# A two-layer graph kernel: GpSimd's reports of landed gathers in the first sweep, three quads late and with subtraction

**Profiler page.** How to read it: one execution, slowest core, us unless ns; L and a number is a source line. 1 busy time by engine, 2 the same in 40 slices (tenths; PEclk the granted TensorE clock), 3 DMA queues, 4 the chain that set the end, 5 groups by cost and what they waited for, 6 DMA issues and landing times. The chain is left out here.

```text
span 5954.0 us, 73916 instructions
## 1 busy us (share of the span) xinstructions
PE 3650.6 (61%) x15077; PEld 2428.4 (41%) x15078; DVE 3069.5 (52%) x6656; ACT 1484.3 (25%) x6132; POOL 3619.3 (61%) x3589
## 2 busy tenths in 40 slices
PE   5888887777778787749999999832112222221222
PEld 3666666666666666524444445621000000000000
DVE  7655555555555555589999999861111111111112
ACT  2222222222222222256666664520000000000000
POOL 3666666666666666525555554017777777777777
PEclk9998989999999999969999999865555555555555
DMA  7443434333333333323333333141111111111112
GB/s 122 122 118 109 116 110 114 110 113 111 111 113 111 113 112 111 108 89 112 109 111 109 111 110 87 29 69 39 40 40 40 40 40 40 40 40 40 40 40 59
DMA packets 618643, 505.61 MB, mean 85 GB/s; under 512 B 433544, under 2 KB 446882, under 8 KB 618183
## 3 DMA queue, kind: packets, MB, share of 16 engines
q1 hardware_dynamic: 431914, 254.52, 16.0%
q0 software_dynamic: 101184, 130.04, 9.8%
q10 hardware_dynamic: 85341, 118.99, 5.9%
HBM read 374.02 MB, written 128.35 MB: 84 GB/s over the span
## 5 line engine op out<-in xcount | busy, mean ns | idle before, releaser
L1535 POOL DMA_INDIRECT BR<-g2D,mS x1564 | 1479.2, 946 | 703.3 <-issue 694.4
L586 POOL DMA_INDIRECT BR<-hD,AL x1308 | 1245.4, 952 | 767.5 <-issue 328.9
L1562 PE MATMUL PS<-BR,ZR 128*128 x1664 | 389.5, 339 | 1551.4 <-SPq L1512 1515.6
L616 PE MATMUL PS<-Wz,BR 128*128 128x264 f32 x3328 | 1116.2, 419 | 129.4 <-issue 91.5
L679 DVE SCALAR_TENSOR_TENSOR PS<-PS,a 128x528 f32<-128x528 f32 x832 | 596.0, 716 | 1098.3 <-PE PS L617 1084.7
L1577 DVE TENSOR_TENSOR ZR<-PS,ZR 128x512 bf16<-128x512 f32 x416 | 286.9, 691 | 1610.7 <-PE PS L1562 1610.3
L617 PE MATMUL PS<-BR 128*128 x3328 | 1084.7, 410 | 0.0
L940 PE MATMUL PS<-BR,ZR 128*128 128x329 f32 x3328 | 1028.5, 469 | 26.9 <-POOL BR L926 20.9
L1562 PEld LDWEIGHTS PS<-BR,ZR 128*128 128x128 bf16 x1664 | 173.1, 104 | 1767.8 <-SPq L1512 1563.2
L926 POOL TENSOR_TENSOR BR<-ZR,BR 128x768 f32<-128x768 f32 x416 | 615.5, 1480 | 417.7 <-ACT BR L912 415.8
L954 DVE TENSOR_TENSOR BR<-BR,PS 128x329 f32 x1664 | 813.5, 489 | 20.3 <-PE PS L940 13.7
(11 more groups left out here) (280 smaller groups left out, 2327.5 us busy)
## 6 DMA issues: line engine op xcount, KB each, us to landing
zD<-ZR ACTq DMA_DIRECT2D x416, 256.0 KB, 2.1
ZR<-zD SPq DMA_DIRECT2D x416, 256.0 KB, 2.6
BR<-relD SPq DMA_DIRECT2D x105, 512.0 KB
ZR<-ea SPq DMA_DIRECT2D x1664, 32.0 KB
BR<-g2D,mS POOLq DMA_INDIRECT x1564, 2.4
BR<-hD,AL POOLq DMA_INDIRECT x1308
AL<-hD SPq DMA_DIRECT2D x28, 224.0 KB, 2.6
BR<-hD,lmS POOLq DMA_INDIRECT x256
```

What stands on the lines that cost most here:

```text
L586: Q.indirect_dma_start(HT[:, (t % G) * F:(t % G) * F + F], None, hD, bass.IndirectOffsetOnAxis(at_src, 0)).then_inc(hs[q % 16], 16)
L616: P.matmul(m, zo1[:, p % 2, (j % 2) * 128:(j % 2) * 128 + 128], Wz, start=True, stop=False)
L1535: Q.indirect_dma_start(ring3[:, j * 192:j * 192 + 192], None, g2D, bass.IndirectOffsetOnAxis(mS[:, (j // 16) % 4, j % 16:j % 16 + 1], 0)). ...
L1562: ins = P.matmul(sums, oh3[:, (j // 4) % ONES, j % 4, :], rows, start=False, stop=False, skip_group_check=True)
```

**Old kernel.**

| what | value |
|---|---|
| time, median of 3 | 5958.88 us (5958.56 to 5962.59) |
| profiled execution, span | 5954.0 us |
| POOL (GpSimd) busy | 3619.3 us, 61% |
| PE (TensorE matmul) busy | 3650.6 us, 61% |
| DVE (VectorE) busy | 3069.5 us, 52% |
| ACT (ScalarE) busy | 1484.3 us, 25% |
| first sweep's gathers | 256 + 1308 |
| ScalarE's row copies waiting on the reports | 1084.7 us over the sweep |

**Computes.**

```python
h = relu(layernorm(x))
x_l, x_r = h @ W_l + b_l, h @ W_r + b_r            # 4 heads x 64
# self loops are added: ea of node n = mean of its edges' ea
m = leaky_relu(x_l[src] + x_r[dst] + ea @ W_e, 0.2)
alpha = softmax over the edges of each dst of (m . att)
out = mean over heads of segment_sum(x_l[src] * alpha, dst) + bias
x = x + relu(gamma * (out - mu) * rsqrt(var + eps) + beta)
h = relu(layernorm(x))
x = x + segment_mean(h[src], dst) @ w_l.T + b + h @ w_r.T
```

**Modification.** GpSimd used to issue eight gathers and then wait for both of their quads and report them. Now it issues a quad and then waits for the quad three before it and reports that. The sixteen semaphores were waited on at growing values; now they are waited on at 64 and GpSimd subtracts 64 from four of them once in four quads. Three waits against a register's value clamp it at 1 first, in a register of their own.

```diff
-    hs, landed = sems("hs", 16), nc.alloc_semaphore("landed")
+    h1, landed = sems("h1", 16), nc.alloc_semaphore("landed")
...
+    held = {e: e.alloc_register(f"held{n}") for n, e in (("a", A), ("p", P), ("s", S))}
+
+    def bounded(eng, reg, top):
+
+        eng.reg_alu(held[eng], reg, 1, ALU.max)
+        return eng.snap(held[eng], min_val=1, max_val=top)
...
+    LATER = 3
+
     def gather_sources():
 
+        def report(q):
+            Q.wait_ge(h1[q % 16], 64).then_inc(landed, 1)
+            if q % 4 == 3:
+                Q.inc_swdge_sem(h1[q % 16 - 3:q % 16 + 1], [64] * 4, mode="sub")
+
+        last = NG3 // 4
         for t in range(NG3):
             q = t // 4
...
             Q.indirect_dma_start(HT[:, (t % G) * F:(t % G) * F + F], None, hD, bass.IndirectOffsetOnAxis(at_src, 0)
-                                 ).then_inc(hs[q % 16], 16)
-            if t % 8 == 7 or t == NG3 - 1:
-                for done in range(q - t % 8 // 4, q + 1):
-                    Q.wait_ge(hs[done % 16], 64 * (done // 16 + 1)).then_inc(landed, 1)
+                                 ).then_inc(h1[q % 16], 16)
+            if t % 4 == 3 and q >= LATER:
+                report(q - LATER)
+        for q in range(last - LATER, last):
+            report(q)
         close(hf)
...
-                        A.wait_ge(landed, A.snap(needs[q], min_val=1, max_val=NG3 // 4))
+                        A.wait_ge(landed, bounded(A, needs[q], NG3 // 4))
...
-                    P.wait_ge(flushed, P.snap(gate[8 + j // 8], min_val=1, max_val=50 - BANKS))
+                    P.wait_ge(flushed, bounded(P, gate[8 + j // 8], 50 - BANKS))
...
-                    P.wait_ge(landed3, P.snap(gate[j // 8], min_val=1, max_val=NG3 // 4))
+                    P.wait_ge(landed3, bounded(P, gate[j // 8], NG3 // 4))
...
-        A.wait_ge(placed, A.snap(ends_r[g % 16], min_val=1, max_val=NS // 4))
+        A.wait_ge(placed, bounded(A, ends_r[g % 16], NS // 4))
```

More of the change, by code:

```diff
@@ L493, in build @@
     NQ = G // 4
-    hs, landed = sems("hs", 16), nc.alloc_semaphore("landed")
+    h1, landed = sems("h1", 16), nc.alloc_semaphore("landed")
+    assert [q.num for q in h1] == list(range(h1[0].num, h1[0].num + 16))
     es, st, mr, mb, mf = flows("es", 8), flows("st", 8), flows("mr", 4), flows("mb", 2), flows("mf", 2)
```

**Predicted.** TensorE was taken to bound the first sweep: 1890 us for 1664 slots plus about 100 for issue, 1990 us, 380 less than about 2370. Predicted: 5,579 us, range 5,505 to 5,690.

**After the run.** The edit saved 7.1% of the run time.

| | before | after |
|---|---|---|
| median, same chip | 5960.74 us (5958.56 to 5969.84, 4 runs) | 5542.37 us (5539.14 to 5543.78, 4 runs) |
| ratio | 1 | 0.9295, 95% interval 0.9282 to 0.9308 |
| profiled execution, span | 5954.0 us | 5541.3 us |

The account below looks back on a forecast made before the run.

Parts of the forecast that it names:

- the stops: First sweep: GpSimd stops 2.27 us after each eight gathers, its sequencer awaiting the last landing; late reports should remove this.
- the pace of the third sweep: First sweep's 1540 gathers would run at the third sweep's 1.253 us each: 1930 us, 440 less.
- TensorE as the limit at 1990 us: First sweep: 1664 slots at 1.135 us make 1890 us; idle time for issue adds about 100.
- The slack in the window of tokens: First sweep: late report leaves two of six quads, about 10 us, which should carry ScalarE's loads of registers.
- The cost of the added instructions: Extra register operation per quad, on waiting engines, costs nothing visible; third sweep's 0.26 us subtractions open no visible gap.
- The way to a slower end: First sweep: each quad, not every second, pays about 2.25 us; 391 x 7.25 = 2835 us, about 6,425 us; slower 0.02.

**Why the prediction was right, and where its sum was off.**

- **Main cause.** The prediction said that the time sits in the stops: GpSimd's sequencer waited after each eight gathers until the newest of them had landed, and the engine stood still for 2.27 us. That is what the change removed, and it is the cause of the gain: GpSimd's idle time between the first and the last gather of the first sweep fell from 935.1 to 499.3 us. With the late reports and the clamped registers, but the semaphores counted as before, the kernel took 5537.9 us against 5948.4 of the kernel before on the same chip; with the subtraction and the clamped registers, but the reports as before, it took 5963.1; with each quad (four gathers) reported straight after its gathers, so that twice as many stops arise, 6323.6 (one run).
- **The removed stops and the new pace.** The prediction took the pace of the third sweep, which gathers for the second layer without stops, 1.253 us a gather, for the first sweep: 1930 us for the 1540 gathers that follow ScalarE's first row copy. From 139.63 us, when that copy let GpSimd go on, to the end of the last gather at 2092.0 it was 1952 us, 1.268 us a gather: a gather took 0.962 us in the mean, against 0.946 in the third sweep. This term was 22 us too low, and it is the one that set the end. Why a gather is slower here is not shown.
- **The step that was mis-sized: TensorE as the limit at 1990 us.** The prediction carried over 1.135 us of TensorE a slot (one tile's work, five matmul instructions) from the trace before, with the lowered clock in it, and took TensorE and not GpSimd as what ends the sweep. In the trace after, TensorE's busy time from 500 to 1500 us is 907.62 us for 848 slots, 1.070 us, at a mean granted clock of 0.98 where it was 0.93. With its 115 us of waits for issue, 1664 slots come to an estimated 1896 us, below GpSimd's 1952. The clock fell after pauses: a pair of these matmuls took 0.61 us at the 2.4 GHz level, and 1.09 us at the 1.2 GHz level soon after a wait of 2.64 us for ScalarE, and such waits shrank from 143.2 to 27.3 us in the same 1000 us. So the removed stops also gave TensorE speed, and the saving was 418 us and not 380. With half of the gathers left out the kernel took 5502.7 us, 35 us below the late reports with the semaphores counted as before: that is how far the next limit lies, and by it the sweep's row copies span 1925 us, 29 more than the estimate of 1896. The forecast of 5579 us lies only 37 us above the measured time although it named the wrong engine as the limit: its TensorE term, too high, happened to lie only 38 us above what GpSimd took. That nearness is luck; the cause of the gain was foreseen.
- **The slack in the window of tokens.** GpSimd may be six quads ahead of what ScalarE has started; ScalarE gives it a token for each quad that it starts. The prediction said that a lag of three leaves two quads of slack, and that this should carry ScalarE's loads of registers. No time was lost, but not for want of slack: with a lag of five quads, which leaves none by that count, the kernel took 5539.2 us, and with a lag of one 5536.6. The reckoning left out that the sequencer reports by what it has passed on, not by what the engine has done; with lag five it ran twelve gathers ahead. With lag five a quad was reported when the engine was eight gathers past it; twelve gathers, 15 us, were still in hand for ScalarE to answer in.
- **The cost of the added instructions.** The prediction expected nothing visible of the added register operations, and nothing of the subtraction. Where the sequencer runs ahead, the subtraction shows no cost: with and without it the ratios to the kernel before are 0.9295 and 0.9304, whose intervals overlap. With the reports as before, so that the engine stops, subtraction and clamped registers together cost 14.6 us (1.0024, interval 1.0014 to 1.0033). The two were not measured apart, and no run leaves the clamped registers out (the diff has four such waits).
- **The way to a slower end.** The prediction's slower outcome was a stop at each quad, about 6425 us; provoked by a lag of zero, it gave 6323.6. A quad took 7.10 us in place of 7.25, and only the 385 quads behind the first row copy pay, where the sum had 391. It did not come about with a lag, as one quad's own 5.0 us of work covers the landing.

**What to carry to other kernels.**

An engine that issues gathers and waits for the newest of them pays landing and restart as idle time at each such wait; waiting for the quad before the newest was already enough here (5536.6 us), and lags of three and five quads gained nothing more. When a wait is moved back, count the lead of the sequencer and not only that of the engine, and look for the next limit with a clock that the removed pauses no longer lower: TensorE's cost a slot, read beside the pauses, was 6 to 7% too high here. Leaving half of the suspected engine's work out measures how far away that next limit is.

**What the runs showed of the hardware.**

With a lag of five, GpSimd's sequencer was twelve gathers ahead of the gathers that its engine had started, at 1200.5 us and at the four other reports looked at between 600 and 1403 us; with lag three it was nine or ten ahead. Twelve is also the count at the first report with lag five, at 101.9 us, when 24 gathers had been passed on and 12 started. The six tokens given at the start cover those 24, and with lag one the same first quad was reported at 94.8 us, so neither a token nor a landing held the sequencer back there: it could pass on no more than twelve ahead. The Trainium skill, "Advanced Engine Details and Errata", section "Engine Queue Depths", gives GpSimd a queue depth of 8 on this chip. The count here is larger, and for how far ahead gathers are passed on the measurement decides; whether the two count the same thing is not shown.

In steady state with lag one, a quad was reported while the engine was one to four gathers past it, that is within about 5 us of its last gather. In the kernel before, the report came 1.45 us after the last gather ended. The Trainium skill, "DMA: Bandwidth & Descriptors", section "Anatomy of one DMA — SWDGE (gpsimd) path", says that a semaphore wait happens on the issuing sequencer before dispatch; the traces agree: with lag three the engine had nine or ten gathers in hand at these reports and from 500 to 1500 us was idle for 0.3 us at most before a gather, and in the kernel before it ran out of gathers and stood still for 2.27 us.
